# Attention by pairs of heads in quarters of 512 columns, masks added by TensorE

### Which function is being tuned?

```python
keys = jnp.einsum('btd,hod->bhto', x, Wk3)
queries = jnp.einsum('btd,hod->bhto', x, Wq3)
values = jnp.einsum('btd,hod->bhto', x, Wv3)
dot = jnp.einsum('bhqe,bhke->bhqk', queries, keys) / jnp.sqrt(jnp.float32(e))
causal = jnp.tril(jnp.ones((t, t), dtype=bool))
dot = jnp.where(causal, dot, jnp.float32(-jnp.inf))
attn = jax.nn.softmax(dot, axis=-1)
out = jnp.einsum('bhqk,bhke->bqhe', attn, values).reshape(b, t, h * e)
return out @ Wu.T + bu
```

### Which lines change?

Two heads are worked together. A quarter is 256 queries; with both heads it makes 512 columns, laid out as query tile, head, query. A piece is 128 keys by a quarter of both heads: 512 columns, or 256 for the last key tile of a quarter; 20 a pair in place of 24. The order of the pieces in a quarter is listed. The mask of a diagonal piece becomes a fourth product accumulated into the scores, identity by mask in bf16, 256 columns for both heads; VectorE's addition goes. A quarter's queries are two times three products of 256 columns. Peak products of both heads with up to 256 columns share the bank as one unit (20 units a pair), and are made 12 steps ahead. The masked peak search writes its unused sums to PSUM instead of SBUF. Side work, copies, routing and scatters are given new steps.

```diff
             NH1 = NC // 2
-            PIECES = [(half, kt, max(kt - NH1 * half, 0) * P, HALF - max(kt - NH1 * half, 0) * P)
-                      for half in range(2) for kt in range(NH1 * (half + 1))]
-
-            PEAKS = [(i, k0, min((i + 1) * P - k0, HALF), (i + 1) * P <= k0 + HALF)
-                     for i in range(NC) for k0 in range(0, (i + 1) * P, HALF)]
+            NQ = NC // 2
+            PAIRS = NH // 2
+            ORDER = ((0, 1), (0, 2, 1, 3), (0, 4, 1, 2, 5, 3), (0, 6, 1, 2, 3, 7, 4, 5))
+            PIECES = [(quarter, kt, HALF // 2 if kt == 2 * quarter + 1 else HALF) for quarter in range(NQ) for kt in ORDER[quarter]]
             NP = len(PIECES)
-            assert NP == 12 and len(PEAKS) == NP
-            NG_ = B * NH
+            FIRST_PIECE = [[x_[0] for x_ in PIECES].index(quarter) for quarter in range(NQ)] + [NP]
+
+            UNITS = []
+            for i in range(NC):
+                for k0 in range(0, (i + 1) * P, HALF):
+                    n = min((i + 1) * P - k0, HALF)
+                    both_heads = [(i, hh, k0, n, (i + 1) * P <= k0 + HALF, hh * n if 2 * n <= HALF else 0) for hh in range(2)]
+                    UNITS += [both_heads] if 2 * n <= HALF else [both_heads[0:1], both_heads[1:2]]
+            assert NP == 20 and len(UNITS) == NP
+            LAST_UNIT = [max(m_ for m_, u_ in enumerate(UNITS) if u_[0][0] // 2 == quarter) for quarter in range(NQ)]
+            NG_ = B * PAIRS
             LAG = 3
+            LEAD = 12
             RP = 5
             RS = 3
-            FIRST_PEAK = [m_ for m_, x_ in enumerate(PEAKS) if x_[0] >= NH1][0]
+            RQ = 5
+            RF = 4
 
...
+            QUERY_AT = {3: 0, 8: 1, 12: 2, 18: 3}
+            OUT_AT = {6: (0, 0), 7: (0, 1), 10: (1, 0), 11: (1, 1), 16: (2, 0), 17: (2, 1)}
+            OUT_LATE = {4: (3, 0), 5: (3, 1)}
+            COPY_AT = {5: 0, 9: 1, 15: 2}
+            COPY_LATE = 3
+            TOKENS_AT = {9: 0, 13: 1}
+            WEIGHTS_AT = {0: 0, 2: 1, 14: 2}
+            INPUTS_AT = {1: 0, 9: 1, 13: 2, 15: 3}
...
-                    def queries(g, half):
-                        b, h = g // NH, g % NH
-                        cols = slice(half * HALF, (half + 1) * HALF)
-                        to = side_bank(a["q_ready"], 2 * g + half + 1)
+                    def queries(g, quarter):
+                        b, h0 = g // PAIRS, 2 * (g % PAIRS)
+                        cols = slice(quarter * 2 * P, (quarter + 1) * 2 * P)
+                        to = side_bank(a["q_ready"], NQ * g + quarter + 1).rearrange("p (i h q) -> p i h q", h=2, q=P)
                         pe.wait_ge(a["xT_ready"], 2 * (b + 1))
-                        mm3(to, [qk_w[:, h, k, :] for k in range(2)], [xT[:, b % 2, k, cols] for k in range(2)], True, True
-                            ).then_inc(a["q_filled"], 1)
+                        for hh in range(2):
+                            last = mm3(to[:, :, hh, :], [qk_w[:, h0 + hh, k, :] for k in range(2)],
+                                       [xT[:, b % 2, k, cols].rearrange("p (i q) -> p i q", q=P) for k in range(2)], True, True)
+                        last.then_inc(a["q_filled"], 1)
 
                     def peak_scores(g, m_):
-                        b = g // NH
-                        i, k0, n, diag = PEAKS[m_]
-                        pe.wait_ge(a["q_high"], 2 * g + i // NH1 + 1)
+                        b = g // PAIRS
+                        quarter = UNITS[m_][0][0] // 2
+                        pe.wait_ge(a["q_high"], NQ * g + quarter + 1)
                         need2(pe, "peak_found", g * NP + m_)
-                        t.matmul(bank[3][:, 0:n], qT[:, g % 2, 0, i * P:(i + 1) * P], xT[:, b % 2, 0, k0:k0 + n],
-                                 start=True, stop=True).then_inc(a["peak_ready"], 1)
+                        for i, hh, k0, n, diag, col in UNITS[m_]:
+                            q0 = (2 * (i % 2) + hh) * P
+                            last = t.matmul(bank[3][:, col:col + n], qT[:, q_buffer(g, quarter), 0, q0:q0 + P], xT[:, b % 2, 0, k0:k0 + n],
+                                            start=True, stop=True)
+                        last.then_inc(a["peak_ready"], 1)
 
                     def scores(T):
                         g, p = of(T)
-                        b = g // NH
-                        half, kt, q0, n = PIECES[p]
+                        b = g // PAIRS
+                        quarter, kt, n = PIECES[p]
                         to = bank[T % RS]
                         need2(pe, "high_ready", T - RS + 1)
-                        if q0 == 0 and kt == 0:
-                            pe.wait_ge(a["q_ready"], 2 * g + half + 1)
-                            pe.wait_ge(row_set[half], 16 * NH1 * (g + 1))
-                        cols = slice(half * HALF + q0, half * HALF + q0 + n)
-                        mm3(to[:, 0:n], [xT[:, b % 2, k, kt * P:(kt + 1) * P] for k in range(2)],
-                            [qT[:, g % 2, k, cols] for k in range(2)], True, True).then_inc(a["scores_ready"], 1)
+                        if p == FIRST_PIECE[quarter]:
+                            pe.wait_ge(a["q_ready"], NQ * g + quarter + 1)
+                            pe.wait_ge(row_set[quarter], 16 * 4 * (g + 1))
+                        last = mm3(to[:, 0:n], [xT[:, b % 2, k, kt * P:(kt + 1) * P] for k in range(2)],
+                                   [qT[:, q_buffer(g, quarter), k, HALF - n:HALF] for k in range(2)], True, not is_diag(T))
+                        if is_diag(T):
+                            last = t.matmul(to[:, 0:2 * P].rearrange("p (h q) -> p h q", q=P), ident_bf[:, :],
+                                            mask_after[:, :].unsqueeze(1).to_broadcast([P, 2, P]), start=False, stop=True)
+                        last.then_inc(a["scores_ready"], 1)
 
                     def attend(T):
                         g, p = of(T)
-                        b = g // NH
-                        half, kt, q0, n = PIECES[p]
-                        if kt == 0:
-                            need2(pe, "u_copied", 2 * g + half - 1)
+                        b = g // PAIRS
+                        quarter, kt, n = PIECES[p]
+                        if p == FIRST_PIECE[quarter]:
+                            need2(pe, "u_copied", NQ * g + quarter - 1)
                             pe.wait_ge(a["xtok_ready"], 2 * (b + 1))
                         pe.wait_ge(a["low_ready"], T + 1)
-                        mm3(bank[4 + half][:, q0:HALF], [x_tok[:, b % 2, k, kt, :] for k in range(2)],
-                            (phi[:, T % RP, 0:n], plo[:, T % RP, 0:n]), kt == 0, kt == NH1 * (half + 1) - 1
+                        mm3(bank[4 + quarter % 2][:, HALF - n:HALF], [x_tok[:, b % 2, k, kt, :] for k in range(2)],
+                            (phi[:, T % RP, 0:n], plo[:, T % RP, 0:n]), p == FIRST_PIECE[quarter], p == FIRST_PIECE[quarter + 1] - 1
                             ).then_inc(a["attended"], 1)
 
...
                     for T in range(T0, T1):
                         g, p = of(T)
-                        if is_head(g):
+                        if is_pair(g):
                             scores(T)
-                        if is_head(g + 1):
-                            peak_scores(g + 1, p)
+                        if is_pair((T + LEAD) // NP):
+                            peak_scores(*of(T + LEAD))
...
                     def exponentials(T):
-                        n = PIECES[T % NP][3]
+                        n = PIECES[T % NP][2]
                         act.wait_ge(a["scores_ready"], T + 1)
-                        if is_diag(T):
-                            act.wait_ge(a["diag_masked"], diags_before(T) + 1)
-                        need2(act, "low_ready", T - RP + 1)
-                        s_.activation(pf[:, T % RP, 0:n], bank[T % RS][:, 0:n], ACT.Exp)
+                        need2(act, "low_ready", T - RF + 1)
+                        s_.activation(pf[:, T % RF, 0:n], bank[T % RS][:, 0:n], ACT.Exp)
                         need2(act, "attended", T - RP + 1)
                         s_.activation(phi[:, T % RP, 0:n], bank[T % RS][:, 0:n], ACT.Exp).then_inc(a["high_ready"], 1)
 
...
-                    def find_peak(g, m_):
-                        i, k0, n, diag = PEAKS[m_]
+                    def find_peaks(g, m_):
+                        quarter = UNITS[m_][0][0] // 2
                         dve.wait_ge(a["peak_ready"], g * NP + m_ + 1)
-                        if i < NH1:
-                            if g >= 2:
-                                dve.wait_ge(row_set[0], 16 * NH1 * (g - 1))
-                            to = nmax[:, g % 2, i:i + 1]
-                        else:
-                            to = peak[:, g % 2, m_:m_ + 1]
-                        if diag:
-                            need2(dve, "peak_found", g * NP + m_)
```

(197 more changed lines are left out.)

110 lines of the change are left out of this document (48 added, 62 removed).

### Where does the old version spend its time?

The page is one execution under the profiler, slowest core; times in us unless marked ns, Lnnn a source line. Parts: engine busy times, 40 slices in busy tenths (PEclk is TensorE's granted clock), DMA queues, the critical chain, the costliest instruction groups (busy, mean ns, idle before and its releaser), DMA issues. The chain is left out here.

```text
span 2523.6 us, 43545 instructions
## 1 busy us (share of the span) xinstructions
PE 2283.6 (90%) x12771; PEld 1895.5 (75%) x12771; DVE 1674.2 (66%) x4523; ACT 1343.7 (53%) x3319; POOL 1631.4 (65%) x1773
## 2 busy tenths in 40 slices
PE   4798999999995999999999999999999998499994
PEld 2577777777773888888888888888888887388883
DVE  5677877877745667777767777777677775244444
ACT  3566655655641666666666666666666665133231
POOL 3678878877951566577676675766767767355551
PEclk9988878887885999999999999999999998699996
DMA  2930000000000001001010010010100100355555
GB/s 96 387 113 10 9 9 1 9 1 1 18 1 17 9 2 24 2 12 31 3 37 4 8 35 2 12 30 6 37 2 11 32 4 30 107 197 192 189 190 201
DMA packets 135423, 131.16 MB, mean 52 GB/s; under 512 B 82886, under 2 KB 101360, under 8 KB 135191
## 3 DMA queue, kind: packets, MB, share of 16 engines
q1 hardware_dynamic: 124950, 107.12, 13.9%
q0 software_dynamic: 9088, 17.07, 2.0%
q10 hardware_dynamic: 1152, 4.19, 0.4%
HBM read 64.78 MB, written 65.10 MB: 51 GB/s over the span
## 5 line engine op out<-in xcount | busy, mean ns | idle before, releaser
L1162 POOL TENSOR_TENSOR plo<-pf,phi 128x512 fp32r<-128x512 f32 (+3 forms) x768 | 775.4, 1018 | 417.8 <-ACT phi L1385 388.5
L1383 ACT ACTIVATE pf<-psum 128x512 f32<-128x512 f32 (+3 forms) x768 | 379.4, 494 | 483.8 <-PE psum L1223 339.0
L1385 ACT ACTIVATE phi<-psum 128x512 fp32r<-128x512 f32 (+3 forms) x768 | 377.2, 491 | 0.0
L1272 PE MATMUL psum<-xT,qT 128*128 128x512 f32 (+3 forms) x768 | 285.7, 372 | 44.0 <-DVE nmax L1528 29.8
L1528 DVE CUSTOM_DVE_ANT_0 masked<-psum,ahead_wide 128x128 f32<-128x128 f32 (+3 forms) x512 | 248.1, 485 | 66.5 <-PE psum L1272 62.2
L1221 PE MATMUL psum<-phi,x_tok 128*128 128x512 f32 (+3 forms) x768 | 289.1, 376 | 0.8 <-POOL plo L1162 0.8
L1221 PE MATMUL psum<-qT,xT 128*128 128x512 f32 (+3 forms) x768 | 266.3, 347 | 2.4 <-DMA qT<-nmax 1.8
L1223 PE MATMUL psum<-qT,xT 128*128 128x512 f32 (+3 forms) x768 | 266.8, 347 | 0.0
L1222 PE MATMUL psum<-qT,xT 128*128 128x512 f32 (+3 forms) x768 | 266.3, 347 | 0.0
L1223 PE MATMUL psum<-phi,x_tok 128*128 128x512 f32 (+3 forms) x768 | 265.3, 345 | 0.0
L1222 PE MATMUL psum<-plo,x_tok 128*128 128x512 f32 (+3 forms) x768 | 265.3, 345 | 0.0
(11 more groups left out here) (272 smaller groups left out, 5394.7 us busy)
## 6 DMA issues: line engine op xcount, KB each, us to landing
wg<-turned_w SPq DMA_DIRECT2D x39, 874.0 KB, 4.5
routed<-empty SPq DMA_DIRECT2D x1, 34056.0 KB, 96.0
xg<-routed SPq DMA_DIRECT2D x39, 264.0 KB, 4.2
qT<-nmax SPq DMA_DIRECT2D x512, 0.5 KB
y<-chosen SPq DMA_DIRECT2D x8, 1024.0 KB, 10.2
turned_w<-wT SPq DMA_DIRECT2D x8, 874.0 KB
x_in_sb<-in_x SPq DMA_DIRECT2D x8, 512.0 KB, 3.5
out<-o_st ACTq DMA_DIRECT2D x8, 512.0 KB, 5.6
```

The lines of the kernel that those rows point to most:

```text
L1162: g_.tensor_tensor(plo[:, T % RP, 0:n], pf[:, T % RP, 0:n], phi[:, T % RP, 0:n].bitcast(F32), ALU.subtract).then_inc(a["low_ready"], 1)
L1272: t.matmul(bank[3][:, 0:n], qT[:, g % 2, 0, i * P:(i + 1) * P], xT[:, b % 2, 0, k0:k0 + n], start=True, stop=True).then_inc(a["peak_ready" ...
L1383: s_.activation(pf[:, T % RP, 0:n], bank[T % RS][:, 0:n], ACT.Exp)
L1385: s_.activation(phi[:, T % RP, 0:n], bank[T % RS][:, 0:n], ACT.Exp).then_inc(a["high_ready"], 1)
```

### How long did it take before?

| what | value |
|---|---|
| time, median of 3 (lowest, highest) | 2534.36 us (2527.73, 2534.69) |
| the profiled execution, time / span | 2525.61 us / 2523.6 us |
| mean granted TensorE clock | 0.921 of full speed |
| busy over the span: TensorE, VectorE, ScalarE, GpSimd | 2283.6, 1674.2, 1343.7, 1631.4 us |
| busy from 1000 to 1400 us (attention), same order | 388.31, 289.74, 248.40, 271.74 us, granted clock 1.00 |

### What did the forecast say?

The prediction took TensorE to bound the attention stage and summed 2534 before, less 4 for issue and 44 for waits, to 2486 us, range 2440 to 2532.

### What happened to the run time?

The kernel needs nearly the same time, 0.23% less.

| kernel | median us (lowest, highest, runs) | ratio to before (95% interval) |
|---|---|---|
| before | 2530.66 (2525.04, 2539.41, 20) | 1 |
| changed | 2526.20 (2519.02, 2531.27, 20) | 0.9977 (0.9966, 0.9988) |

The change saves 4.5 us by the medians. The forecast was 2486 us, a gain of 48; the range held the time, the size of the gain was missed by a factor of ten. The page after has a span of 2517.9 us with TensorE busy for 2253.2 us and VectorE for 1613.6 us: 30 and 61 us less work than before, and almost none of it in the time.

A forecast was written before the change was run, and what follows sets the result against it.

The forecast's parts named there:

- TensorE sets the pace: Attention stage, 1000 to 1400 us: TensorE busy 388 of 400 us, VectorE 290, GpSimd 272, ScalarE 248, at full granted clock.
- Issue: TensorE's product starts in attention: 26.2 us a head pair before, 25.0 after; less mask and query products, some 4 us gained.
- Waits: Weight loads for attention's peak products idle 84.7 us in 1250 us, waiting for VectorE; half taken as recovered, about 44 us.
- VectorE's work per step then mostly fits: Attention steps: with masks on TensorE, 20 handshakes a pair instead of 24 and longer steps, VectorE mostly keeps up.
- The masks were named as the cause of the waits: VectorE in attention: each diagonal piece puts a 293 ns mask ahead of the peak search, 150 us in all.
- The way to the other side: Attention's peak products: the wait for VectorE grows by half instead, time about 2572 us; slower given chance 0.12.

### Why the prediction missed

The main cause: the change also gave the routing of the image before new steps, and put VectorE's normalising of its rows right behind work of GpSimd that it needs: the inverse deviations that it multiplies by, with the last scatters (indirect DMAs that read the rows of the image before that) ahead of them. VectorE takes its work in order, so once an image it stood 3.2 us for GpSimd and then normalised for 3.2 us; the search for the softmax's maximum behind it came late, and TensorE, whose next rough scores wait for that search, was idle for 4.75 us and lost 1.5 us or more at half its clock after that. An image took 164.5 us before and after. With nothing altered but the steps of GpSimd's deviations and scatters, both earlier, the kernel took 2490.9 us and an image 159.1 us: 40 us gained on the kernel before, where the change alone gained 4.5.

Point by point:

- *TensorE sets the pace.* This held. 256 more mask products made the kernel 24 us slower, so its issue is on the path.
- *Issue: pieces and queries together save 35 us over 32 pairs, the mask products cost 31, net 4.* The sizes held in the main. A mask product takes 0.12 us in TensorE's order; issued twice, the 256 of them lengthened the kernel by 24 us (some 18 to 30), so not all of it may reach the time. An estimate with the finer distances between starts in the traces (0.232, 0.176, 0.118 and 0.109 us from 512 to 128 columns), over all products whose number changed, gives a net gain of 9 us where the prediction had 4.
- *Waits: half of the 84.7 us in which the weight loads of the peak products idle come back, 44 us, since the masks leave VectorE.* Here lies the step that failed: "VectorE's work per step then mostly fits". It was concluded from masks, outputs and queries, and the routing's new steps were not set against GpSimd's queue, so VectorE's waits for GpSimd stood at nothing in the sum. In the changed kernel the same idle time is 81.5 us, six gaps of 4.8 us among it. With deviations and scatters early it is 59.7 us, a gain of 25 and not 44 us in the same 1250 us.
- *The masks were named as the cause of the waits.* They were a part of it. With the masks put back on VectorE (and the deviations early, with the stall still there) that idle time grew by 26.7 us and the time stayed the same, 2530.4 against 2528.8 us. So with the stall, moving the masks bought about what the products cost. But the long gap was 3.65 us in the one kernel and 4.96 in the other, some 8 us in all, so this doesn't show that the masks are neutral without the stall; that was not tried.
- *The way to the other side: joined peak units, and outputs and queries on consecutive steps, make VectorE late.* VectorE was late, but for another reason: the wait named at the long gaps is the one for GpSimd's deviations.

Three runs show how the stall hangs together. The profile names the deviations, but making these early alone changed nothing (2528.8 us): VectorE then waited 3.4 us for the last scatter, whose source rows it overwrites. The scatters early alone brought 2498.4 us, since two scatters less went ahead of the deviations; both brought 2490.9 us. It is the place in GpSimd's queue that the two waits share. Of the 40 us of that kernel, some 9 are issue by the estimate above, which leaves about 30 to shorter waits; how much of these the masks, the fewer handshakes and the wider pieces hold was not separated.

### What carries over to other kernels?

When work is regrouped into new steps, list for every moved instruction what it waits for on the other engines and how far behind those run: here GpSimd ran behind VectorE, and the old distance of four steps had hidden that. Where a wait names one releaser, look for what else the instruction must wait for before taking that one away. A gap that comes once per period and is longer than any before is to be read ahead of all sums: here six of them, and the slow clock after them, held most of the 35 us that came back when they went.

### What did the runs show of the hardware?

- After TensorE had been idle for 4.75 us in an otherwise dense stretch, the granted clock went to 0.50, the 1.2 GHz level, and was back at 1.00 in the window from 1672 us; products of 512 columns started 0.43 us apart in between, and 0.23 after. Behind the gaps of 1.13 us, with deviations and scatters early, the windows show 1.00 throughout. Shorter gaps than 4.75 us can bring it too: with the scatters alone early the clock was at 0.50 from 1492 to 1494 us behind one of seven gaps of 1.9 us, and in the kernel before from 1274 to 1277 us behind one of seven gaps of 1.5 us. The Trainium skill, "TensorE: Matmul & The Clock Gate", section "What's actually happening", has the gate set by how busy the engine has been recently, with these two levels; the trace agrees, 0.50 and 1.00.
- Three normalising operations (128x128, float32, from SBUF to SBUF) took 1.7 to 3.3 us where GpSimd's subtractions ran beside them in the runs shown; a single one takes 0.34 us in the median, and where no such operation of GpSimd ran at the time none took over 0.35 us in any run. The Trainium skill, "SBUF — State Buffer", section "Who interferes with whom", says that VectorE and GpSimd share one pair of SBUF ports as an exclusive lock, that tensor_scalar, the operation here, is one that can take it, and that the later one is then blocked for the other's whole instruction. The trace agrees: 3.19 us for three of them beside three subtractions of 3.15 us together.
- GpSimd's power of 128x8 values takes 1.67 us in the records, more than its subtraction of 128x512 (1.29 us). So the deviations are not small work in its queue.
